# Graph attention stream: the scaling of gathered rows on VectorE by groups, and edge preparation inside the stream's program

### What is the reference?

```python
z = s_self[:, edge_row] + s_neigh[:, edge_col]
e = where(z > 0, z, 0.2 * z) * adj_val
ex = exp(e - segment_max(e, edge_row)[edge_row])
alpha = ex / segment_sum(ex, edge_row)[edge_row]
out = segment_sum(alpha[:, None] * feats[edge_col], edge_row)   # then + bias, relu
```

### Which lines change?

ScalarE no longer scales. VectorE does, with one multiplication for eight pairs and all four heads (2048 numbers per partition), four times a block. Edge preparation loses its own program: its steps run at the head of the stream's program, with its buffers inside the large buffer that later holds the accumulator. Its order is new: chunk numbers come from a product of ones with a comparison, the destination indices of the first 416 pairs are made before everything else, and ScalarE then fills the first index buffers. ScalarE clears the accumulator in 7 pieces once the preparation's buffers are free; VectorE did so with one memset. The sort's buffers move into the same large buffer.

```diff
@@ ScalarE
-            def scale(k, b, slots):
-                for s in slots:
-                    for h in range(H):
-                        cols = slice(h * FO, (h + 1) * FO)
-                        ins = nc.scalar.activation(rows[:, b, s, cols], rows[:, b, s, cols], ACT.Copy,
-                                                   scale=rows[:, b, s, HF + h:HF + h + 1])
-                    ins.then_inc(scaled, 1)
...
             def step(k, b, turn):
-                act.wait_ge(ex_made, 2 * k + 2)
-                scale(k, b, range(0, 6))
                 if there(k + 1) and not (isinstance(k, int) and k == 0):
                     fill(2 * k + 3, (2 * b + 3) % (2 * RB))
-                scale(k, b, range(6, 12))
                 if there(k + 1):
                     head(k + 1)
-                scale(k, b, range(12, 24))
...
+            take(1, pair_idx[:, 0:half], wide[1][:, 0:half])
+            act.wait_ge(pair_copied, 1)
             for j in range(4):
                 fill(j, j)
+            take(3, pair_w[:, 0:half], wide[3][:, 0:half])
...
+            act.wait_ge(links_made, 1)
+            act.wait_ge(rel_stored, 32)
+            for lo in range(0, NT, 7):
+                ins = nc.scalar.activation(acc[:, lo:lo + 7, :].rearrange("p t d -> p (t d)"),
+                                           zero[:, 0:1].to_broadcast([P, 7 * (HF + H)]), ACT.Copy)
+            ins.then_inc(zeroed, 1)
             head(0)
             exponents(0, 0)
@@ TensorE
+            for q in range(Q):
+                pe.wait_ge(passes_made, q + 1)
+                for b in range(2):
+                    ins = nc.tensor.matmul(wide[0][:, b * 512:b * 512 + half], ones_b[:], passes[:, q, b * half:(b + 1) * half],
+                                           start=(q == 0), stop=(q == Q - 1))
+            ins.then_inc(chunk_done, 1)
...
+            product(dstB, wide[1], 0).then_inc(pair_done, 1)
+            pe.wait_ge(codes_ready, 2)
+            product(srcB, wide[2], 0)
+            pe.wait_ge(pick_ready, 2)
+            product(srcB, wide[2], 1).then_inc(pair_done, 1)
+            product(in_w, wide[3], 0).then_inc(pair_done, 1)
@@ VectorE
+            code(dstB, spare_k, 0, N - 1)
+            picks(0)
+            code(srcB, spare_w, 13, LOW)
+            picks(1)
...
-            nc.vector.memset(acc[:], 0.0).then_inc(started, 1)
...
+            def scale(k, b, g):
+
+                dve.wait_ge(ex_made, 2 * k + 2)
+                group = rows[:, b, g * GP:(g + 1) * GP, :]
+                feat = group[:, :, 0:HF].rearrange("p s (h o) -> p s h o", o=FO)
+                nc.vector.tensor_tensor(feat, feat, group[:, :, HF:HF + H].unsqueeze(3).to_broadcast([P, GP, H, FO]),
+                                        ALU.mult).then_inc(scaled, GP)
...
                 if more:
                     sum_self(k + 1)
+                scale(k, b, 0)
                 fade_row(k, tile)
+                scale(k, b, 1)
                 add(k, tile, range(0, 8))
                 select(k, 2)
+                scale(k, b, 2)
                 add(k, tile, range(8, 11))
                 if later:
                     turn_hot(2 * k + 5)
                 add(k, tile, range(11, 16))
                 select(k, 3)
+                scale(k, b, 3)
```

More of the change, by code:

```diff
@@ L1 @@
+import math
 from contextlib import ExitStack
@@ L93, in sem, with inside @@
         return nc.alloc_semaphore(name=name)
-    xnT, G = m["xnT"], m["G"]
-    key, wgt = m["key"], m["wgt"]
-    xnT_s = sb("xnT_s", [P, 2, KB, P])
[L98 to L102, removed]
+    def inside(lo, *dims):
+        n = math.prod(dims)
+        names = " ".join("abcd"[:len(dims)])
+        return m["big"][:, lo:lo + n].rearrange(f"p ({names}) -> p {names}", **dict(zip("abcd", dims)))
+    width = P * -(-(-(-E // P) + 1) // P)
+    key, wgt = inside(0, 2, width), inside(2 * width, 2, width)
+    m["key"], m["wgt"] = key, wgt
+    xnT = inside(8 * width, KB, NT * P)
+    tail_at = 8 * width + KB * NT * P
+    G = sb("G", [P, KB, D])
+    xnT_s = sb("xnT_s", [P, 2, KB, P])
+    wqkv = inside(tail_at, KB, 3 * INNER)
+    tail_at += KB * 3 * INNER
+    wgat = inside(tail_at, KB, FEAT)
+    tail_at += KB * FEAT
+    wout = inside(tail_at, PAIRS, D)
+    tail_at += PAIRS * (D)
+    attn = inside(6 * width + PAIRS * P, 2, HF)
+    assert PAIRS * P + 2 * HF + 512 <= 2 * width
+    bout, ones = sb("bout", [1, D]), sb("ones_row", [1, P])
     stats = sb("stats", [P, NT, 6])
@@ L110, in nodes_and_sort @@
     KB3 = 3
-    k_sb = sb("k_sb", [P, KB3, INNER])
-    v_sb = sb("v_sb", [P, KB3, INNER])
-    squares = sb("squares", [P, 2, 2 * INNER])
+    k_sb = inside(tail_at, KB3, INNER)
+    tail_at += KB3 * INNER
+    v_sb = inside(tail_at, KB3, INNER)
+    tail_at += KB3 * INNER
+    squares = inside(tail_at, 2, 2 * INNER)
+    tail_at += 2 * (2 * INNER)
     var = sb("var", [P, 2, 2 * MH])
@@ L118, in nodes_and_sort @@
     eps = sb("eps", [P, 1])
[L119 to L124, removed]
+    dots_sb = inside(6 * width, PAIRS, P)
+    t_sb = inside(tail_at, PAIRS, D)
+    tail_at += PAIRS * (D)
+    wqT = inside(tail_at, PAIRS, D)
+    tail_at += PAIRS * (D)
+    srcb, dstb = inside(4 * width, WIDE).bitcast(I32), inside(5 * width, WIDE).bitcast(I32)
+    mask = inside(6 * width + PAIRS * P + 2 * HF, 512)
     table = sb("table", [P, NT, H])
@@ L781 @@
 RB = 2
[L784 to L914, removed]
-                                 ACT.Copy).then_inc(pair_copied, 1)
-            act.wait_ge(rel_flipped, 1)
-            nc.scalar.activation(turned[:, 0:PAIRS // P, :], banks[0][:, 0:PAIRS // P * P].rearrange("p (q l) -> p q l", l=P),
-                                 ACT.Copy).then_inc(flip_copied, 1)
-            rest = PAIRS - PAIRS // P * P
[L920 to L926, removed]
-                dve.wait_ge(link.sem, link.value())
-            for kind, shift in ((0, 13), (1, 0)):
-                nc.vector.tensor_scalar(code_i[:, kind, :], key[:, 0:CH].bitcast(I32), shift, LOW,
-                                        ALU.logical_shift_right, ALU.bitwise_and).then_inc(link.sem, 1)
-                link.local += 1
-            dve.wait_ge(link.sem, link.value())
-            nc.vector.tensor_copy(srcB[:], code_i[:, 0, :].rearrange("p (q l) -> p q l", l=P)).then_inc(src_ready, 1)
-            nc.vector.tensor_scalar(dstB[:], code_i[:, 1, :].rearrange("p (q l) -> p q l", l=P), N - 1, None,
-                                    ALU.min).then_inc(src_ready, 1)
-            dve.wait_ge(last_turned, 1)
-            chain(nc.vector.tensor_copy(tile_i[:], banks[0][0:1, 0:CH]))
-            chain(nc.vector.tensor_scalar(tile_i[:], tile_i[:], 7, None, ALU.logical_shift_right))
-            chain(nc.vector.tensor_scalar(tile_i[:], tile_i[:], NT - 1, None, ALU.min))
-            dve.wait_ge(made, 3)
-            nc.vector.tensor_tensor(step_f[:], tile_i[:], iota_f[0:1, :], ALU.add).then_inc(step_ready, 1)
-            dve.wait_ge(step_spread, 1)
-            for q in range(QJ):
-                chain(nc.vector.tensor_scalar(junk[:], banks[1][:, 0:NCH], place_f[:, q:q + 1], 0.0, ALU.is_lt, ALU.add,
-                                              accum_out=chunk_of[:, q:q + 1]))
-            dve.sem_inc(chunk_ready, 1)
-            dve.wait_ge(chunk_turned, 1)
-            nc.vector.tensor_copy(chunk_row[:], banks[0][0:1, 0:QJ * P]).then_inc(chunk_row_ready, 1)
-            dve.wait_ge(chunk_row_ready, 1)
-            chain(nc.vector.tensor_tensor(tile_row[:], iota_f[0:1, 0:QJ * P], chunk_row[:], ALU.subtract))
-            chain(nc.vector.tensor_scalar(tile_row[:], tile_row[:], float(NT - 1), None, ALU.min))
-            chain(nc.vector.tensor_scalar(shift_row[:], tile_row[:, 0:PAIRS], -float(P), None, ALU.mult))
-            dve.wait_ge(chunk_spread, 1)
-            for q in range(Q):
-                ins = nc.vector.tensor_scalar(split(pick[:, q, :]),
-                                              banks[1][:].rearrange("p (b n) -> p b n", b=2)[:, :, 0:half],
-                                              place_f[:, q:q + 1], None, ALU.is_equal)
-            ins.then_inc(pick_ready, 1)
-            tiles = tile_row[:, 0:PAIRS].rearrange("u (g k) -> u g k", k=PACK)
-            chain(nc.vector.tensor_copy(word[:], tiles[:, :, PACK - 1]))
-            for k in range(PACK - 2, -1, -1):
-                chain(nc.vector.scalar_tensor_tensor(out=word[:], in0=word[:], scalar=float(1 << TILE_BITS), in1=tiles[:, :, k],
-                                                     op0=ALU.mult, op1=ALU.add))
-            chain(nc.vector.tensor_copy(m["pair_tiles"][:], word[:]))
-            dve.wait_ge(pair_done, 1)
-            nc.vector.tensor_copy(split(rel[:]), banks[0][:].rearrange("p (b n) -> p b n", b=2)[:, :, 0:half]).then_inc(rel_copied, 1)
-            dve.wait_ge(rel_copied, 1)
-            nc.vector.tensor_copy(m["pair_rel"][:], rel[:])
-            dve.wait_ge(last_rel_done, 1)
```

(212 more changed lines are left out.)

### Where does the old version spend its time?

How to read it: one execution, slowest core, us unless ns; L and a number is a source line. 1 busy time by engine, 2 the same in 40 slices (tenths; PEclk the granted TensorE clock), 3 DMA queues, 4 the chain that set the end, 5 groups by cost and what they waited for, 6 DMA issues and landing times. The chain is left out here.

```text
span 2689.5 us, 41822 instructions
## 1 busy us (share of the span) xinstructions
PE 1879.8 (70%) x8298; PEld 1342.1 (50%) x8299; DVE 1742.2 (65%) x3929; ACT 1400.2 (52%) x4846; POOL 1347.6 (50%) x1298
## 2 busy tenths in 40 slices
PE   3898876666354667666666666666567399999966
PEld 2555443443122444344443444433366399999955
DVE  5988769889834566666666656665686254444468
ACT  2554443333104768677786877877643144444434
POOL 2322210000027777777777777776057466666622
PEclk9999985555576778787776868778755699999988
DMA  5000000000024444444444444443337233333444
GB/s 160 21 23 19 19 13 0 0 0 0 0 60 135 127 126 133 126 126 128 125 134 123 128 127 125 132 127 96 131 82 123 56 106 105 105 105 105 104 151 158
DMA packets 133687, 246.30 MB, mean 92 GB/s; under 512 B 32246, under 2 KB 81702, under 8 KB 133558
## 3 DMA queue, kind: packets, MB, share of 16 engines
q0 software_dynamic: 54288, 141.35, 18.9%
q1 hardware_dynamic: 70628, 94.58, 11.6%
q10 hardware_dynamic: 8642, 9.08, 1.5%
HBM read 209.63 MB, written 35.27 MB: 91 GB/s over the span
## 5 line engine op out<-in xcount | busy, mean ns | idle before, releaser
L1135 POOL DMA_INDIRECT big<-feat_d,idx_a x832 | 833.5, 1002 | 259.9 <-issue 253.0
L1167 ACT ACTIVATE big<-big 128x64 f32<-128x64 f32 x3328 | 803.7, 333 | 0.8
L1247 PE MATMUL sums<-big 128*128 128x260 f32 x1664 | 649.1, 514 | 86.3 <-DVE big L1395 51.5
L1395 DVE TENSOR_TENSOR big<-big,sums 128x260 f32 x832 | 352.6, 424 | 319.1 <-PE sums L1247 243.6
L1247 PEld LDWEIGHTS sums<-big 128*128 128x128 f32 x1664 | 340.5, 240 | 203.2 <-ACT big L1167 117.9
L2008 PEld LDWEIGHTS p_h<-xT,w_sb 128*128 128x128 f32 x1856 | 227.6, 194 | 5.9
L2008 PE MATMUL p_h<-xT,w_sb 128*128 128x128 f32 x1856 | 228.1, 277 | 0.0
L291 ACT ACTIVATE wgt<-wgt 128x896 f32<-128x896 f32 (+2 forms) x153 | 137.6, 900 | 173.4 <-DVE wgt L566 155.6
L2019 PE MATMUL p_o<-w_sb,hT 128*128 128x256 f32 x928 | 219.6, 379 | 1.1 <-DVE w_sb L1957 1.1
L1898 POOL DMA_INDIRECT moe_d<-x_out,x_to x116 | 137.8, 1188 | 139.2 <-DVE x_idx L1937 96.5
L1211 PEld LDWEIGHTS p_self<-score_parts,hot_t 128*128 128x128 bf16 x832 | 91.7, 110 | 224.7 <-issue 177.3
(11 more groups left out here) (363 smaller groups left out, 3227.2 us busy)
## 6 DMA issues: line engine op xcount, KB each, us to landing
big<-code_d SPq DMA_DIRECT2D x52, 512.0 KB
big<-in_L_ffn_w_dram SPq DMA_DIRECT2D x32, 512.0 KB, 10.5
b_sb<-in_L_ffn_b_dram SPq DMA_DIRECT2D x116, 128.0 KB, 3.0
big<-feat_d,idx_a POOLq DMA_INDIRECT x832
big<-moe_d SPq DMA_DIRECT2D x7, 1792.0 KB, 9.9
feat_d<-feat_sb SPq DMA_DIRECT2D x49, 130.0 KB, 1.9
y_d<-Y ACTq DMA_DIRECT2D x7, 896.0 KB, 8.6
X<-in_x_dram SPq DMA_DIRECT2D x6, 1024.0 KB, 11.9
```

The source lines that it names most:

```text
L1135: nc.gpsimd.indirect_dma_start(out=rows[:, b, lo + s, :], out_offset=None, in_=m["feat_d"], in_offset=bass.IndirectOffsetOnAxis(idx[:, par ...
L1167: ins = nc.scalar.activation(rows[:, b, s, cols], rows[:, b, s, cols], ACT.Copy, scale=rows[:, b, s, HF + h:HF + h + 1])
L1247: nc.tensor.matmul(sums[s % RING][:, 0:HF + H], onehot[:, s // GP % 2, s % GP, :], rows[:, b, s, :], start=True, stop=True).then_inc(summe ...
L1395: nc.vector.tensor_tensor(of, of, sums[s % RING][:, 0:HF + H], ALU.add).then_inc(added, 1)
```

### How fast was the old version?

| | us |
|---|---|
| median of 3 runs | 2690.95 (2688.07 to 2692.87) |
| profiled execution, its own time | 2691.49 |
| span of its trace | 2689.5 |
| VectorE busy | 1742.2 (65%) |
| TensorE busy | 1879.8 (70%) |
| ScalarE busy | 1400.2 (52%) |
| GpSimd busy | 1347.6 (50%) |

### What did the forecast say?

The prediction took VectorE, at 45.6 us a block over the gathers' 42.0, as the new limit: 2691 us plus 90 over 25 blocks, minus 62 for the earlier start, about 2716; it predicted 2715 us, range 2655 to 2750.

### Faster or slower?

The edit cost 3.0% of the run time.

The kernel takes 2769.32 us (median of 8 runs, 2767.97 to 2774.65) against 2691.15 us before (8 runs): slower, ratio 1.0296, 95% interval 1.0285 to 1.0308. I had predicted 2715 us and a range up to 2750 us.

A forecast was written before the change was run, and what follows sets the result against it.

The forecast's parts named there:

- the limit it named: Edge stream: VectorE, at 45.6 us a block over the gathers' 42.0, becomes the limit; 25 blocks lose 3.6 us each, 90 us.
- the gathers set the pace before: Edge stream before the change: GpSimd issues 32 gathers per block at 1.31 us each, 42.0 us a block.
- The step that failed: Edge stream after the change: gathers stay at 42.0 us a block, and VectorE at 45.6 us becomes the limit.
- the sum: Whole kernel: 2691 + 90 - 62 = about 2716 us, after rounding for a slightly shorter last block.
- the scaling takes 2.3 us, four times a block: VectorE in the edge stream: scaling 2048 elements takes 2.3 us, four times a block, adding 9 us.
- VectorE needs 45.6 us a block: Edge stream: 34.8 us of work, 7.8 us idle before adds and some 3 us for round trips and loop start.
- the waits before its adds: VectorE in the edge stream: each add sits idle 0.32 us even behind its own previous add, 7.8 us a block.
- a count of 24: VectorE in the edge stream: about 24 adds a block sit idle 0.32 us each, 7.8 us.
- the first block starts 62 us earlier: Start of the stream: early indices and no program boundary put the first gather near 721 us, the first block about 62 us earlier.
- the last block gets slightly shorter: End of the edge stream: a slightly shorter last block, entering the forecast only as rounding to about 2716 us.
- The side that would have been faster: Edge stream: VectorE's waits absorb the scaling, blocks stay at 42 us, time 2630 to 2640 us; chance of faster 0.30.

### Why was the prediction right in its direction and wrong in its size?

Main cause: VectorE's multiplication with two inputs in SBUF stalls GpSimd's indirect gathers, which set the pace of the stream. A gather that overlaps one took 2.04 us on average, where undisturbed ones took 0.955. So the gathers of a block went from 42.0 us to 47.4, and the 25 blocks between the first and the last scores lost 133 us; the earlier start gave back 57. With the exponentials read from PSUM, hence one SBUF input, and the multiplication as long as with two (2.28 us), overlapping gathers took 1.02 us, GpSimd had time to spare, and the kernel took 2746 us instead of 2769. With VectorE's adds cut from 0.42 to 0.16 us (by leaving out the feature columns) and the two SBUF inputs kept, the kernel was no faster (2774 us): VectorE's time was not what the blocks waited for. With both at once it took 2657 us. So VectorE's own work is a second limit close behind the stalled gathers, and either limit alone makes the kernel slower than before: with the stall taken away it still took 1.9% longer. The forecast direction was no luck; the limit it named was there, but another lay above it. The Trainium skill, page "SBUF — State Buffer", section "Who interferes with whom", states that a VectorE instruction with two SBUF inputs contends with a GpSimd instruction that reads SBUF, and that one with at most one SBUF input, outside the two-port modes, does not; the trace agrees, 2.04 us against 1.02. The same section tells of a probe in which a tensor_tensor (the multiplication here is one) did not stall a DMA, and infers that what it takes is not needed for generating descriptors. That does not carry over to these gathers (2.04 us against 0.955), whose indices lie in SBUF; that the reading of the indices is what waits is not shown by a run.

Point by point:

- That the gathers set the pace before was right: 1.31 us each, 42.0 us a block.
- The step that failed: the prediction kept the gathers at 42.0 us a block after the change and let VectorE become the limit above them. The gathers went to 47.4 us and still set the pace. What the scaling does to a gather stood in the sum at nothing.
- That the scaling takes 2.3 us, four times a block, was right: 2.29 us.
- That VectorE needs 45.6 us a block was 0.7 us short: with the stall removed, and no gather to wait for, a block took 46.3 us. Over 25 blocks that is 17 us. VectorE's work was 34.3 us there (34.8 forecast) and its idle time 12.0 (10.8 forecast). The term that was too small is the waits before its adds, 10.1 us a block where the prediction had 7.8 (from a count of 24 that it read from no row).
- The rest of the error in the blocks is the stall: 47.5 us measured against 46.3, 1.2 us a block, 30 us in all. The two limits lie so close that taking away either alone gains little; the stall had to be counted as 42.0 to 47.4 us on the gathers, not as an addition to VectorE's work.
- That the first block starts 62 us earlier was 57 us, near enough; the first gather came at 726.4 us, not 721. That the early start is a gain by itself is shown by the kernel with the merge and ScalarE's scaling: 2650 us, 43 us faster than before.
- That the last block gets slightly shorter was wrong: from the last scores to the next stage it took 50.7 us instead of 43.3, with the last four scalings on VectorE between its adds. The stages behind the stream were 4.3 us longer in this trace; why was not looked into.
- The side that would have been faster, with VectorE's waits absorbing the scaling at 42 us a block, failed twice: the gathers did not stay at 42 us, and without the stall VectorE's block still took 46.3 us.

The hint stood in the trace before. There, 143 of the 832 gathers lie over a one-hot selection, which also reads two tensors from SBUF, and took 1.23 us on average against 0.957 for the others. Such a pair of the kernel before, with an undisturbed gather behind it:

```profile
1407.20 1.22 DVE L1375 TENSOR_TENSOR big<-lane,pair_rel 128x1024 f32<-128x1024 f32 x1
1407.59 1.65 POOL L1135 DMA_INDIRECT big<-feat_d,idx_a  x1 [0.31 <-issue]
...
1409.54 0.95 POOL L1135 DMA_INDIRECT big<-feat_d,idx_a  x1 [0.30 <-issue]
```

The gather ends at 1409.24, 0.8 us after the selection, and so did the others: the 100 gathers that began under a selection there ended 0.81 to 0.93 us after it. From that an estimate was possible. Gathers start 1.25 us apart, so one begins under every scaling of 2.29 us, on average 0.63 us into it. It ends 2.29 - 0.63 + 0.82 = 2.48 us after its start, 1.5 us later than an undisturbed one. Four times a block that is 6 us, which makes 48 us a block of the old 42.0 (measured: 47.4).

### What carries over to other kernels?

When work moves to an idle or faster engine, ask not only whether it fits there, but what it does to the engine that sets the pace: here VectorE's operations with two SBUF inputs lengthen GpSimd's indirect DMAs. Look in the old trace for pairs of the two that overlap, and compare their lengths with those that stand alone; for this multiplication one input in PSUM, or the work on ScalarE, avoided it. Where two limits lie close together (here 1.2 us a block), one experiment that removes one of them shows little, and only removing both shows the size.

### What did the runs show of the hardware that was not expected?

- The multiplication's stall depends on where its second input lies, not on its length: the same 128x2048 multiplication took 2.29 us with both inputs in SBUF and 2.28 us with one in PSUM, and overlapping gathers took 2.04 and 1.02 us.
- What waits is the start of a gather. The 100 that began under a two-input scaling ended 0.81 to 0.84 us after it, so nearly all of their own 0.95 us came after; in the trace before, the 96 that were already under way when a selection began took at most 0.95 us.
- VectorE's comparison of 2048 bf16 numbers, whose other input is one number per partition, holds gathers too, but is short (0.75 us). In the trace after, 27 gathers that began under one ended 0.81 us after it, and 21 that were 0.2 to 0.35 us under way ended 0.12 to 0.16 us after it; on average the 57 that lay over one took 0.99 us. With the exponentials read from PSUM, where it fell at another moment, the 30 that lay over one took 1.21 us.
- ScalarE's scaling of the same rows, in the kernel with the merged preparation, left the gathers at 1.00 us.
